# Second cross-attention: value products ahead of the projections of keys and values

### Which function is being tuned?

```python
q = x @ Wq.T
k_raw = context @ Wk.T
v_raw = context @ Wv.T
...
q = _rmsnorm(q)
k = _rmsnorm(k)
scores = jnp.einsum('bhnd,bhmd->bhnm', q, k) * scale
attn = jax.nn.softmax(scores, axis=-1)
out = jnp.einsum('bhnm,bhmd->bhnd', attn, v)
```

### What does the change do?

In `l1_xattn` on TensorE, `mix(b, t)`, the 32 products with values, is issued directly behind the scores of the next tile, and no longer behind the projections and mean squares. The waits inside each function, and the other engines' programs, are the same.

```diff
                             scores(b, t + 1, u)
                         elif more:
                             scores(b + 1, 0, 1 - u)
+                        mix(b, t)
                         b2, j2 = after(b, j, 2)
                         if more or j + 2 < NCH:
                             if step < 2:
...
                             project_values(bv, tv)
                         if step == 2 and (more or j + 2 < NCH):
                             mean_squares(b2, j2)
-                        mix(b, t)
                         if t == 0:
                             turn_batch(b)
                         if t == 1:
```

### What does the profiler show before the change?

One profiled execution on the slowest core, in us unless ns is written; L12 is line 12 of the kernel. 1 busy time (PEld: TensorE's weight loads), 2 busy tenths in 40 slices (PEclk: granted clock), 3 DMA queues, 4 the chain that ended last, 5 costly groups with the idle time before them and its releaser, 6 DMA issues.

```text
span 970.7 us, 27867 instructions
## 1 busy us (share of the span) xinstructions
PE 893.9 (92%) x11560; PEld 599.4 (62%) x11560; DVE 395.9 (41%) x875; ACT 443.0 (46%) x825; POOL 34.4 (4%) x56
## 2 busy tenths in 40 slices
PE   6899997999999798899999999999999996769997
PEld 4778774777677553465656566666566664555554
DVE  3677764444344523223233232323232323444444
ACT  2777762332232123555566655665556563332110
POOL 0111110000000000000000000000000000300000
PEclk9999997999999799799999999999999998788999
DMA  3333340111225001134332434323343313001221
GB/s 125 63 61 63 64 120 22 44 43 44 86 82 162 1 0 23 39 68 78 52 70 59 72 73 72 73 42 75 64 78 68 56 24 100 1 1 41 89 65 38
DMA packets 57865, 58.28 MB, mean 60 GB/s; under 512 B 13364, under 2 KB 53812, under 8 KB 56628
## 3 DMA queue, kind: packets, MB, share of 16 engines
q1 hardware_dynamic: 57780, 56.99, 26.3%
HBM read 41.94 MB, written 0.52 MB: 44 GB/s over the span
## 4 chain that ended last, share of the span: by engine, by line
PE 78%; ACT 6%; DMA 5%; DVE 5%; issue 3%; SPq 2%; DVEq 0%; POOL 0%; POOLq 0%
PE banks L1003 10%; PE banks L950 8%; PE banks L971 7%; PE banks L1018 6%; PE banks L845 6%; PE banks L791 6%; DMA qaT<-r_heads 4%; ACT wa L1375 3%; PE banks L828 3%; PE banks L852 3%; PE banks L809 3%; PE banks L743 2%; PE banks L891 2%; PE banks L687 2%; PE banks L696 2%
## 5 line engine op out<-in xcount | busy, mean ns | idle before, releaser
L1375 ACT ACTIVATE wa<-banks 128x1024 f32<-128x1024 f32 x192 | 186.1, 1021 | 135.2 <-PE banks L1003 135.2
L1003 PE MATMUL banks<-q1bd,k1n 32*128 32x256 f32 (+1 forms) x1664 | 120.6, 404 | 13.8 <-ACT wa L1375 6.0
L971 PE MATMUL banks<-w,big 128*32 128x256 f32 x1664 | 109.6, 382 | 0.0
L950 PE MATMUL banks<-big,w 128*32 128x384 f32 (+1 forms) x1024 | 103.5, 524 | 0.0
L1018 PE MATMUL banks<-wa,big 128*32 128x128 f32 x3072 | 101.5, 273 | 0.0
L1003 PEld LDWEIGHTS banks<-q1bd,k1n 32*128 32x128 f32 (+1 forms) x1664 | 74.9, 182 | 38.7 <-ACT wa L1375 14.1
L1018 PEld LDWEIGHTS banks<-wa,big 128*32 128x32 f32 x3072 | 87.5, 110 | 15.3 <-issue 1.0
L971 PEld LDWEIGHTS banks<-w,big 128*32 128x32 f32 x1664 | 50.2, 110 | 59.1 <-issue 38.5
L1747 DVE COPY big<-banks 128x256 f32<-128x256 f32 x100 | 42.4, 424 | 100.8 <-PE banks L971 100.0
L845 PE MATMUL banks<-xnT,ffn_w 128*128 128x512 f32 x136 | 62.0, 609 | 0.0
L950 PEld LDWEIGHTS banks<-big,w 128*32 128x32 f32 x1024 | 27.1, 110 | 51.2 <-issue 51.2
(11 more groups left out here) (271 smaller groups left out, 1248.0 us busy)
## 6 DMA issues: line engine op xcount, KB each, us to landing
big<-in_ctxT SPq DMA_DIRECT2D x24, 384.0 KB, 4.6
qaT<-r_heads SPq DMA_DIRECT2D x96, 96.0 KB, 3.3
wa<-in_wa SPq DMA_DIRECT2D x8, 1024.0 KB, 4.9
ffn_w<-in_gu SPq DMA_DIRECT2D x17, 256.0 KB, 2.7
big<-in_ctxT SPq DMA_DIRECT2D x8, 512.0 KB, 4.8
qaT<-r_heads SPq DMA_DIRECT2D x32, 128.0 KB, 3.9
ctx_k<-in_ctxT SPq DMA_DIRECT2D x27, 128.0 KB, 2.0
ctx_v<-in_ctxT SPq DMA_DIRECT2D x26, 128.0 KB, 2.0
```

The source lines that it names most:

```text
L950: mm = pe.matmul(key_bank(n, m)[own, 0:w], w1[:, 1, c, m * P + q * QR:m * P + (q + 1) * QR], ctxc[j][:, :, c, :], start=(c == 0), stop=(c ...
L971: mm = pe.matmul(value_bank(b, t)[own], ctxc[j][:, t - CHUNK[j], c, own], w1[:, 2, c, :], start=(c == 0), stop=(c == DC - 1), skip_group_c ...
L1003: mm = pe.matmul(bank[4 + q][0:keys, m * 256:(m + 1) * 256], k1n[j % 2][own, m, o:o + keys], q1bd[u][own, m, :, :].rearrange("p h q -> p ( ...
L1375: act.activation(p1_half(t, m)[0:keys, :], pair[2 + m][0:keys, :], ACT.Exp, scale=HD1 ** -0.5).then_inc(p1_ready, 1)
```

### How long did it take before?

| | before |
|---|---|
| median of 3 runs | 974.46 us (972.9 to 980.62) |
| profiled execution, its own time | 972.76 us |
| its span | 970.7 us |
| PE busy | 893.9 us (92%) |
| ACT busy | 443.0 us (46%) |
| DVE busy | 395.9 us (41%) |
| PE share of the chain that ended last | 78% |
| busy in the window 391 to 812 us: PE / ACT / DVE | 409.08 / 247.09 / 124.03 us of 421 |
| in that window PE matmuls idle for ACT L1375 / DVE k1n L1742 / POOL L1506 | 6.0 / 5.5 / 2.2 us |

### What did the forecast say?

The prediction took TensorE's own queue to bound the second cross-attention. It summed 974.5 + 10 (copy waits) + 3 (later keys) - 1 (better covered copies) = 986.5 and predicted 986 us, range 978 to 991.

### Did it help?

The edit cost 1.2% of the run time.

The changed kernel takes 989.38 us (median of 4 runs, 986.35 to 991.43) against 977.13 us for the kernel before (4 runs, 972.9 to 980.62). The ratio is 1.0125, with a 95% interval of 1.0066 to 1.0183, so it is slower by 12 us. Measured again beside a later experiment, the ratio was 1.0114 (1.0062 to 1.0167).

What follows compares the result with a forecast made beforehand.

Steps and rivals of the forecast that it cites:

- TensorE bounds the stage: Second cross-attention, 391 to 812 us: TensorE busy 409 of 421 us; exponentials and copies cost only where a matmul waits.
- the bare copy: First two tiles of each batch: transposes and fold wait for VectorE's copy of values, 0.62 us in 16 places, 10 us.
- late mean squares: Ends of 7 batches: normalisation starts later, its spread lands 0.4 to 0.5 us later, TensorE waits 3 us more for keys.
- 1 us back: Ends of batches: values whose copy was late behind the wait for keys are better covered, perhaps 1 us back.
- The end that it read: End of a batch in the profile before, where TensorE already waits 1.37 us for keys made from the normalisation's result.
- The two wrong terms, 3 and -1: Ends of batches: 3 us more waiting for keys in 7 batches; perhaps 1 us back from better covered copies of values.
- The strongest way to the other side: All 104 tiles: value projection to scores overlaps better by 0.1 us each, giving back 10 us, ending at 976; within 1%: 0.33.

### Why was the prediction right, and where a term was not?

The main cause. In each of the 8 batches the transposes (step 0) and the fold (step 1) write the PSUM bank from which VectorE must first copy the values just projected. The products with values, 0.98 us of TensorE's time, used to cover this copy; moved ahead of the projections they leave it bare. The trace shows 16 new matmul waits of 0.55 us, 8.8 us in all, and the stage, from the first to the last scores of the second cross-attention, grew from 420.8 to 433.0 us, 9.9 us of it in these 16 steps. Three runs show it to be the cause: with the products put back in these two steps alone the stage took 423.0 us, with the change made in these two steps alone 430.4 us, and with the products early everywhere but the transposes and the fold moved behind the next scores 421.8 us. In that last kernel steps 0 to 2 of a batch took 12.93 us, beside 12.98 before the change and 14.22 with it.

- The prediction said that TensorE bounds the stage and its busy time stays. It did nearly: 409.18 us before, 410.35 after. Every step but those with a named wait was equal within 0.02 us.
- It priced the bare copy at 0.62 us in 16 places, 10 us. The two steps grew from 4.83 to 5.44 or 5.45 us. The trace names 0.55 us of wait at each; the rest is lost overlap, since the transposes can't start in the modelled end of the projection, and it shows in TensorE's busy time of the stage: 1.2 us more with the change everywhere (410.35) and in these steps alone (410.36), 0.2 us more with the products put back in them (409.33). The length of the stage with and without early products in these steps gives the whole: 10.0 us (433.0 less 423.0) and 9.6 us (430.4 less 420.8), 0.60 to 0.63 us a place. Right.
- It held that late mean squares delay the normalisation by 0.4 to 0.5 us and cost 3 us at the ends of batches. The mechanism is right, the size too high: ScalarE stood on average 0.24 us before it normalised the keys of three tiles and 0.34 us before those of four, and the waits for keys grew from 5.5 to 7.8 us, by 2.3 (7.4 in a second profile of the changed kernel). Of this the seven ends of batches that the prediction counted carry only 1.6 us; 0.6 us lie in the last batch, at a place that it didn't name. The end that it read, a wait of 1.37 us, was the longest of the seven; the others were 0.25 to 0.77 us. Moving the mean squares ahead of the products brought the waits to 5.0 us. A part of the difference, by an estimate: ahead of a projection the products hold TensorE for 0.89 us (585.03 to 585.92 in a step with both projections), not for the 0.98 that was assumed.
- It gave 1 us back, since values copied late behind those waits would be better covered. This term was measured at nothing: no matmul waited for such a copy in either kernel, and in the loads of weights, the seven waits for it, 2.3 us before at the projection of values, are 2.3 us after at the products. The wait moved with the order and did not shrink.
- Its sum was 12 us; 10 us, 2.3 us and 0 make 12.3, and the stage grew by 12.2. The two wrong terms, 3 and -1, nearly cancelled, so the sum was better than its parts.
- The forecast was 986 us on a median of 974.46; the measured 989.38 us lies in its range of 978 to 991. Nearly all of the other 3 us lies in the base: the median of the kernel before rose to 977.13 us with one more run. That the medians differ by 12.2 us, as the stage does, is in part luck: the tail, the stages behind the second cross-attention, varies from run to run with the granted clock, and measured a second time the medians differed by 15.8 us (993.25 and 977.49), with a stage of 432.5 us.
- The strongest way to the other side was an overlap that gives back 0.1 us in each of 104 steps. The 4.24 us of a step with both projections, in both orders and in every batch, rules it out.

What stays open: in the profiled execution the tail grew by 1.2 us. On one chip the mean granted clock was 0.961 or more in 14 of 19 executions of the kernel before, but in 4 of 10 of the kernel with the products put back in two steps, whose stage is only 2.2 us longer. On the other it was so in only 3 of 13 executions of the kernel before, and in 6 of 10 of the kernel with transposes and fold behind the scores. So the kernel before meets the lower clock too, and whether the order in the stage has any part in how often is not shown.

### What carries over to other kernels?

When a block of work is moved, ask first what it covered where it stood: look for a pair on the same bank, one engine's write and another engine's read, that had this block between them. Count only places where nothing else is left in the gap; here that was 16 of 104, and they made four fifths of the loss. A wait so laid bare can be closed by another independent block of about its length, here the next scores; it need not be the one that was taken away; but moving a second block (the mean squares) shows that this can lay bare the next pair.

### What did the runs show of the hardware that had not been expected?

The tail, all that comes behind the second cross-attention and that the change does not touch, varied by 8.4 us between profiles, with the granted clock of TensorE. In the changed kernel's first profile it took 159.8 us at 0.89; in its second 167.0 us at 0.84, with the same 736 matmuls, which were busy 140.84 us in place of 133.17. In the kernel before it took 158.6 us. The view of stretches of the changed kernel's second profile, first the whole tail, then three pieces of 5 us in it:

```profile
825.40:992.40 167.00, 140.84 (x736) 90.72 (x728) 71.00 (x180) 36.25 (x74) 7.84 (x16) 0.84 0.11 34
...
865.40:870.40 5.00, 2.72 (x67) 2.24 (x63) 1.01 (x3) 1.65 (x5) 0.00 (x0) 0.84 0.02 3
870.40:875.40 5.00, 4.47 (x22) 3.17 (x14) 2.51 (x3) 2.79 (x6) 0.00 (x0) 0.50 0.00 0
...
905.40:910.40 5.00, 5.00 (x21) 3.60 (x21) 3.92 (x9) 0.60 (x1) 0.00 (x0) 1.00 0.37 95
```

The first two pieces lie in the self-attention. In the first TensorE is busy for 2.72 of 5 us and the clock is granted at 0.84, a mixture of the two levels; in the second it is granted at 0.50, which is 1.2 GHz. The third lies in the experts, dense matmuls, at the full 2.4 GHz. Ten timed runs of one and the same kernel (products late in steps 0 and 1) lay between 975.84 us and 985.36 us, with mean clocks of 0.963 and 0.953. The Trainium skill, "TensorE: Matmul & The Clock Gate", section "What's actually happening", says that the window in which the chip judges TensorE's activity is free-running and does not start with the kernel; by that the same gaps meet the gate at another phase in every run. The spread of one kernel's runs agrees with it, but no run here shows the window itself. For such a kernel the length of the stage that was changed is the sharper measure: 433.0 and 432.5 us in two profiles of the changed kernel, while their whole spans were 984.3 and 992.4 us.
